# Convolution taps of the third and fifth block moved to other places in VectorE's order

### What is the reference?

```python
zxbcdt = jnp.einsum('blc,pc->blp', h, wi)
z = zxbcdt[..., :D_INNER]
xBC = zxbcdt[..., D_INNER:D_INNER + CONV_DIM]
dt = jax.nn.softplus(zxbcdt[..., -NHEADS:] + dtb)
xBC = conv_general_dilated(xBC, cw, ..., padding=[(D_CONV - 1, 0)])   # 4 taps, depthwise
xBC = jax.nn.silu(xBC + cb)
xs, Bm, Cm = ...                       # 512, 64 and 64 channels of xBC
dA = jnp.exp(dt * A)
# scan over the 1024 positions of an image
s = s * dA_t + (dt_t * x_t) B_t;  y = s C_t
y = (y + d_skip * xs) * jax.nn.silu(z)
y = y * rsqrt(mean(y * y) + EPS) * nw
h = jnp.einsum('bld,cd->blc', y, wo)
```

### Which lines change?

VectorE's list gets another order; every instruction stays. In slot 1 the first tap of block 2 comes between mask and mixing of the slot to come, where it stood at the head of slot 2. In slot 2 the three taps of block 4 come in: two ahead of `times_dt`, one between mask and mixing; one stood behind the mixing, two in slot 3. The activation of block 2 goes from between mask and mixing to the head of slot 3.

```diff
--- before.py
+++ after.py
@@ -906,8 +906,9 @@
                     to_come = a.next()
                     before = At(c, k - 1)
                     if a.i == 2:
-                        tap(ahead, 2, 0)
                         tap(ahead, 2, 1)
+                    elif a.i == 3:
+                        activate(ahead, 2)
                     decay_inter(a)
                     if before.l == 1 and (k > 0 or begun):
                         write_tile(before, (before.home + 1) & (TPB - 1))
@@ -918,8 +919,6 @@
                         dt_out(ahead)
                         activate(ahead, 1)
                     elif a.i == 3:
-                        tap(ahead, 4, 1)
-                        tap(ahead, 4, 2)
                         activate(ahead, 3)
                     finish(a)
                     if a.i == 3:
@@ -936,13 +935,15 @@
                         convolve(ahead, 1)
                     elif a.i == 2:
                         convolve(ahead, 3)
+                        tap(ahead, 4, 0)
+                        tap(ahead, 4, 1)
                     times_dt(to_come)
                     mask(to_come)
-                    if a.i == 2:
-                        activate(ahead, 2)
+                    if a.i == 1:
+                        tap(ahead, 2, 0)
+                    elif a.i == 2:
+                        tap(ahead, 4, 2)
                     weigh(to_come)
-                    if a.i == 2:
-                        tap(ahead, 4, 0)
                     if before.i == 3 and before.l == 1 and (k > 0 or begun):
                         out_norm(before)
                     if a.i == 0 and a.j >= 2:
```

### Where does the old version spend its time?

One profiled execution on the slowest core, in us unless ns is written; L12 is line 12 of the kernel. 1 busy time (PEld: TensorE's weight loads), 2 busy tenths in 40 slices (PEclk: granted clock), 3 DMA queues, 4 the chain that ended last, 5 costly groups with the idle time before them and its releaser, 6 DMA issues. The chain is left out here.

```text
span 5135.2 us, 53686 instructions
## 1 busy us (share of the span) xinstructions
PE 4131.3 (80%) x16379; PEld 2544.0 (50%) x16379; DVE 3150.6 (61%) x4584; ACT 1368.9 (27%) x2562; POOL 1870.4 (36%) x1382
## 2 busy tenths in 40 slices
PE   6999999999999999799978522203888849999999
PEld 3555555555555555466656312201444426666666
DVE  5777777777776767455445699997777722222222
ACT  3444444444444444222212100000000012222222
POOL 2444444444444444100000198824788600000000
PEclk9999999999999999999977655556898869999999
DMA  3000000000000000111100100010001100000000
GB/s 99 5 5 5 5 5 5 5 5 5 6 6 5 5 5 5 30 37 47 37 7 0 66 16 0 0 8 4 7 7 7 6 33 8 12 8 8 8 8 12
DMA packets 91651, 71.20 MB, mean 14 GB/s; under 512 B 34326, under 2 KB 85338, under 8 KB 90970
## 3 DMA queue, kind: packets, MB, share of 16 engines
q1 hardware_dynamic: 80090, 65.10, 4.4%
q0 software_dynamic: 11264, 2.91, 1.0%
HBM read 49.88 MB, written 9.44 MB: 12 GB/s over the span
## 5 line engine op out<-in xcount | busy, mean ns | idle before, releaser
L1968 PE MATMUL se_b<-se_spread,se_is_lane 128*128 128x512 f32 (+1 forms) x1056 | 466.0, 581 | 112.0 <-DVE se_spread L1891 112.0
L2256 DVE SCALAR_TENSOR_TENSOR m_z<-m_by,m_gate_in,m_z 128x256 f32<-128x256 f32 x256 | 123.9, 484 | 672.9 <-PE m_by L2168 672.9
L771 DVE SCALAR_TENSOR_TENSOR x_act<-raw,cw,x_act 128x512 f32<-128x512 f32 x396 | 433.6, 1095 | 51.1 <-ACT x_act L485 44.0
L639 POOL TENSOR_TENSOR x_skip<-x_tok,d_half 128x512 f32<-128x512 f32 x129 | 168.0, 1303 | 797.3 <-ACT x_tok L530 797.3
L2159 PE MATMUL m_bh<-m_tokT,gs_w 128*128 128x512 f32 x1024 | 453.7, 596 | 0.0
L2168 PE MATMUL m_by<-gs_w,m_hid 128*128 128x256 f32 x2048 | 452.5, 379 | 0.0
L2168 PEld LDWEIGHTS m_by<-gs_w,m_hid 128*128 128x128 f32 x2048 | 386.6, 190 | 65.3 <-issue 15.3
L1968 PEld LDWEIGHTS se_b<-se_spread,se_is_lane 128*128 128x128 f32 x1056 | 203.8, 207 | 305.7 <-issue 305.7
L812 DVE TENSOR_TENSOR mix<-span,bank 128x1024 f32<-128x1024 f32 x129 | 157.6, 1222 | 267.7 <-ACT span L539 267.7
L281 PE MATMUL bank<-hT,w_in 128*128 128x512 f32 x660 | 311.8, 603 | 2.0 <-ACT hT L467 1.2
L2224 ACT ACTIVATE m_hid<-m_bh,gs_b 128x512 f32<-128x512 f32 x256 | 175.9, 687 | 509.3 <-PE m_bh L2159 509.3
(11 more groups left out here) (339 smaller groups left out, 7961.5 us busy)
## 6 DMA issues: line engine op xcount, KB each, us to landing
m_w<-in_W SPq DMA_DIRECT2D x32, 512.0 KB, 4.2
bc_act<-bc SPq DMA_DIRECT2D x132, 64.0 KB, 2.1
X<-in_x SPq DMA_DIRECT2D x8, 1024.0 KB, 11.0
out<-X SPq DMA_DIRECT2D x16, 512.0 KB
gs_edge<-in_edges SPq DMA_DIRECT2D x1, 4096.0 KB
te_b_word<-in_edges SPq DMA_DIRECT2D x1, 4096.0 KB, 22.2
gs_w<-in_W SPq DMA_DIRECT2D x8, 512.0 KB
se_src_row<-gs_src_rows,se_src_at POOLq DMA_INDIRECT x176, 2.9
```

The costliest lines, as they stand in the source:

```text
L771: nc.vector.scalar_tensor_tensor(out=block_of(a, o), in0=raw[:, o, :, k:k + P], scalar=cw[:, a.l, m, k:k + 1], in1=block_of(a, o), op0=ALU ...
L1968: mm = nc.tensor.matmul(bank[i][:, 0:w], is_lane[u][:, c, :], row[:, o:o + w], start=False, stop=False, skip_group_check=True)
```

### How fast was the old version?

| | |
|---|---|
| Time, median of 3 runs | 5137.91 us (5133.47 to 5141.71) |
| Profiled execution, its span | 5137.04 us, 5135.2 us |
| TensorE (PE) busy | 4131.3 us, 80% |
| VectorE (DVE) busy | 3150.6 us, 61% |
| GpSimd (POOL) busy | 1870.4 us, 36% |
| ScalarE (ACT) busy | 1368.9 us, 27% |
| L771, the taps of x, 396 | 433.6 us, 1095 ns each |
| L812, the mixing, 129 | 157.6 us, 1222 ns each, 267.7 us idle before it |
| 100 to 2000 us: PE, DVE, POOL, ACT busy | 1761.12, 1371.36, 915.70, 875.05 us |

### What was predicted before the run?

TensorE was taken to bound the first stage. Per step, 2.2 us of gap plus 2.5 us of clock less 0.3 us gave 4.4 us, times 31 about 137 us: 5000 us, range 4965 to 5085.

### What happened to the run time?

Faster: a run takes 0.92% less time than it did.

The changed kernel takes 5089.44 us (median of 4 runs, 5089.05 to 5099.32) against 5139.81 us for the kernel before in 4 runs: the ratio is 0.9908, 95% interval 0.9891 to 0.9926. It is faster by 50 us, where 137 us were forecast.

The account below looks back on a forecast made before the run.

Parts of the forecast that it names:

- The place: First stage: TensorE is the limit; once a step its transposes wait up to 3.9 us for VectorE's last fifth-block activation.
- The size of the gap left: Ahead of the next chunk's transposes on TensorE: a gap of about 1.5 us in place of 3.7, gaining 2.2 a step.
- The clock: TensorE's clock, granted at half behind each wait: 2.5 us a step regained if so short a gap no longer lowers it.
- The likeliest case: First stage: the shorter gap no longer lowers TensorE's clock; 4.4 us a step gained, so 5000 us.
- The price of the taps ahead of x times dt: VectorE's x times dt and mixing come later, but TensorE has other products queued: 0.3 us a step charged.
- The other case of the forecast: TensorE's clock still falls behind the gap: 1.9 us times 31 is left, 5079 us; chance one in three.
- The third block's first tap: On VectorE, it falls into a wait for the spans and is free.
- The way to a slower kernel that was feared: Taps beside GpSimd take 2.35 us each, delaying turn of y and mixing; gap stays, 1 us a step lost: 5169 us.

### Why was the prediction right in direction and wrong in size?

- **The place was right.** TensorE limits the first stage, and the transposes that open each step waited on the last activation of the fifth block. Moving its three taps out of VectorE's way to that activation shortened the gap from 3.63 to 2.34 us a step, and the whole kernel from 5139.81 to 5089.44 us.
- **The size of the gap left was wrong: 1.5 us was forecast, 2.34 us came.** Only VectorE's line was followed. The tanh between the last tap and the activation runs on ScalarE, and in the 16 steps of layer 0 it stood behind the scaling of h, which needs the output product that TensorE finishes just before the gap. The taps were done 7 us earlier, and their tanh waited there. With the tanh alone put ahead of the scaling, these gaps fell from about 2.5 to 1.35 us, close to the 1.5 us forecast, and the kernel took 5044.90 us. This is the main cause of the shortfall: 44 of the 87 missing us hang on one place in ScalarE's list.
- **In the 16 steps of layer 1 the sum of y ahead of the activation kept the gap at 2.15 us.** The sum waited 1.30 us there for GpSimd's skip; the prediction named this wait, but worked out no length for it. Moving the skip forward on GpSimd gave nothing (5094.33 us), since VectorE's next two instructions then ran beside GpSimd and took 1.36 and 1.52 us where each had taken 0.69. Putting the tanh ahead of the scaling and the activation ahead of the sum removed the gap of layer 0, cut that of layer 1 to at most 0.66 us, and gave 5021.72 us.
- **The clock was the other wrong step, and the largest term that was missed.** The likeliest case was put as a clock that no longer falls, worth 2.5 us a step; 0.72 us came. Behind 27 of the 32 gaps it still fell, to 0.56 of full in the 3 us behind one of 2.55 us. That a gap of about 1.5 us keeps the clock was right: with the tanh put ahead, it stayed at 1.00 behind all 16 gaps of 1.10 to 1.45 us. So the two misses are largely one: the gap stayed too long, and the clock went with it. Even with tanh and activation both put ahead, where the clock fell in only 7 of the 32 steps, TensorE's busy time was 1.73 us a step below that of the kernel before, still short of 2.5.
- **The price of the taps ahead of x times dt was put too low.** 0.3 us a step was charged; the turn of y waits 0.9 us in the 16 steps of layer 1, 0.45 us a step.
- **The terms as measured** are 1.29 us of gap in place of 2.2, 0.72 of clock in place of 2.5, less 0.45 in place of 0.3: 1.56 us a step in place of 4.4, 88 us less over 31 steps. The other case of the forecast, 5079 us with a clock that falls as before, was too good by its gap as well: it had 1.9 us a step without any gain of the clock, where gap and turn of y gave 0.84.
- **The third block's first tap** was forecast to be free in its new place, and no run speaks against it: with it put back alone, gaps and idle time stayed the same, and the kernel took 5098.39 us in runs that overlap those of the changed kernel.
- The way to a slower kernel that was feared, that gap and clock stay while the taps run at 2.35 us beside GpSimd, did not come: five taps in a row took 4.66 us, and over the whole kernel a tap took 962 ns in the mean, where it had taken 1095.

### What carries over to other kernels?

When work is taken off the way to a late instruction, follow every engine between the two ends, in its own order: here 44 us were held by an instruction of ScalarE that nobody had moved. A gap on TensorE is worth its length and the slower stretch behind it, and the second part may come back only when the gap falls far enough, so the last microsecond can pay more than the first: here 1.29 us less gap a step came with 0.72 us of the clock, and cutting 16 gaps from 2.5 to 1.35 us then brought 17 us of idle time and 23 us of the clock. A wait that ends on GpSimd is not won by reordering GpSimd if the work moved back then runs beside VectorE's instructions on the same path.

### What did the runs show of the hardware that was not expected?

The granted clock fell to 0.50 behind a gap of 2.13 us and stayed at 1.00 behind one of 1.43 us, in the same run, 120 us apart. The length of the gap alone does not settle it: in that run a gap of 2.12 us left the clock at 1.00 too, and so did gaps of 2.54 and 2.55 us in the changed kernel, whose other gaps of 2.54 to 2.64 us lowered it. The windows behind that gap of 2.12 us (it ended at 961.43):

```profile
961.00:964.00 3.00, 2.56 (x12) 1.00 0.00 0
964.00:967.00 3.00, 3.00 (x10) 1.00 0.00 0
```

With tanh and activation both put ahead, 0.49 us and 1.07 us of waiting, with four transposes between them, were followed by 0.60 in one step of layer 1; in a later one, 0.48 and 1.07 us were followed by 1.00.

With GpSimd's skip put ahead of the rises, rises and decay of the state ran beside VectorE. There, a VectorE product of two operands in SBUF and an activation of two took 1.36 and 1.52 us in place of 0.69, while the sum of y, which has one operand in PSUM, took 0.69 us beside the same rises. The Trainium skill says in "SBUF — State Buffer", section "Who interferes with whom", that a VectorE instruction with two SBUF inputs contends with a GpSimd instruction that reads SBUF, and one with at most one SBUF input outside the 2-port modes does not; this trace agrees, by those three durations.
